# Delta rule on one core: 16-row blocks joined to 32 by batched products, sums of squares token-major, and a new order of every engine over five units

## The diff under test

- **Inverse.** Each 32 x 32 block is now cut into two 16 x 16 blocks: 128 blocks on 128 partitions. POOL alone eliminates the two 8 x 8 halves of each (6 rows, 12 instructions a set); DVE joins 8 to 16 (`join8`, two products and two sums a set) and 16 to 32 (`join16`, four and four), each a product of up to 1024 columns and a sum over its last axis. Between the two joins the blocks move between partitions by four DMAs (`move16`). `load_n` is 4 DMAs instead of 1, `store_x` 8 instead of 2, `load_xd` 6 instead of 5; their contiguous runs are 16 floats (64 bytes) or 8 floats instead of 4 KB in `load_n` and `store_x`. `n_d`, `x_d` and `y_d` stay in device memory; `x_d` and `y_d` are filled with zeros once at the start, 2 DMAs.
- **Sums of squares.** `sum_squares` puts tokens on partitions directly: 8 matmuls with 2 columns each. `save_sums` and `turn_sums` are gone, and `turn_k` no longer waits for `lengths`.
- **Order.** A slot serves five units, `c0` to `c4`, each one slot behind the one before; every engine's row is new. With it some waits are other than before.

```diff
-L1A_SPLIT = 12
-    BLOCKS = 2 * TPB * HG * 4
+    PAIRS = 2 * TPB * HG * 4
+    HALF = PAIRS
...
+                        for t in range(2):
+                            own, diag = slice(HALF * t, HALF * (t + 1)), slice(B16 * t, B16 * (t + 1))
+                            sp.dma_start(en[own, :, :], every[:, diag, diag]).then_inc(n_loaded, 16)
+                            sp.dma_start(m21[own, :, :], every[:, 0:B16, B16:B32]).then_inc(n_loaded, 16)
+
+                    def move16(e):
+                        sp.wait_ge(ev_step, sets(e) * EV + EV16)
+                        for t in range(2):
+                            own = slice(HALF * t, HALF * (t + 1))
+                            sp.dma_start(x11[own, :, :], ex[0:HALF, :, B8 * t:B8 * (t + 1)]).then_inc(moved, 16)
+                            sp.dma_start(x22[own, :, :], ex[HALF:2 * HALF, :, :]).then_inc(moved, 16)
...
+                    def slot(c0, c1, c2, c3, c4):
+                        on_set(c2, store_x)
+                        on(c1, store_n, 0)
+                        on(c1, store_n, 1)
+                        on_set(c1, load_n)
+                        on(c3, load_xd, 0)
+                        on(c3, refill_xv, 1)
+                        on(c3, refill_xv, 0)
+                        on_set(c1, move16)
+                        on(c3, load_xd, 1)
+                        on(c0, refill_xa)
...
+                        for u in U:
+                            for r in range(2):
+                                for k in range(2):
+                                    at = N + ((u * 2 + r) * 2 + k) * 2
+                                    last = nc.tensor.matmul(px[:, at:at + 2], th[:, r, k, u * P:(u + 1) * P], g.c("half_sel")[:, 0:2],
+                                                            start=True, stop=True)
...
-                    def save_sums(a):
-                        act.wait_ge(sums_ready, num(a) + 1)
-                        nc.scalar.copy(sq_sums[:, :], px[:, 0:N]).then_inc(sums_saved, 1)
...
+                        nc.vector.tensor_tensor(tmp, left, right, ALU.mult).then_inc(ev_step, 1)
+                        dve.wait_ge(ev_step, done + 1)
+                        nc.vector.tensor_reduce(to, tmp, AX.X, ALU.add).then_inc(ev_step, 1)
...
+                    def slot(c0, c1, c2, c3, c4):
+                        on(c1, begin_mixT, 1)
+                        on(c4, add_read)
```

599 lines of the change are left out of this document (262 added, 337 removed).

## The program it belongs to

```python
q = _causal_conv_silu(x @ w_q, conv_q); k = _causal_conv_silu(x @ w_k, conv_k); v = _causal_conv_silu(x @ w_v, conv_v)
beta = jax.nn.sigmoid(x @ w_b) * 2.0
g = -jnp.exp(A_log) * jax.nn.softplus(x @ w_a + dt_bias)
q = _l2norm(q); k = _l2norm(k)                       # per head, over 64 columns

def step(S, inp):                                    # scanned over the tokens, per sequence and head
    q_t, k_t, v_t, g_t, b_t = inp
    S = S * jnp.exp(g_t)[..., None, None]
    mem = jnp.einsum('bhk,bhkv->bhv', k_t, S)
    delta = (v_t - mem) * b_t[..., None]
    S = S + jnp.einsum('bhk,bhv->bhkv', k_t, delta)
    return S, jnp.einsum('bhk,bhkv->bhv', q_t * scale, S)

rms = o * lax.rsqrt(jnp.mean(o * o, axis=-1, keepdims=True) + EPS)
y = rms * norm_w * jax.nn.silu(x @ w_g)
x = x + y.reshape(Bx, Tx, VDIM) @ w_out
```

## Baseline

| | us |
|---|---|
| median of 3 runs (lowest 7679.3, highest 7691.58) | 7685.26 |
| the profiled execution, its own time | 7679.02 |
| its span | 7677.2 |
| delta rule, main stage in that span (1173 to 4607) | 3434 |
| four slots in it (one sequence, 2524.66 to 2736.31) | 211.65 |

### Its profile

How to read it: one execution, slowest core, us unless ns; L and a number is a source line. 1 busy time by engine, 2 the same in 40 slices (tenths; PEclk the granted TensorE clock), 3 DMA queues, 4 the chain that set the end, 5 groups by cost and what they waited for, 6 DMA issues and landing times. The chain is left out here.

```text
span 7677.2 us, 114380 instructions
## 1 busy us (share of the span) xinstructions
PE 5610.0 (73%) x35294; PEld 3642.6 (47%) x35294; DVE 4594.3 (60%) x14434; ACT 2349.1 (31%) x5453; POOL 1933.1 (25%) x2665
## 2 busy tenths in 40 slices
PE   6759985777777777777777776997897989200389
PEld 3438872444444444444444455885465544100344
DVE  8676655666665566655666645665587520699621
ACT  2323332323223323233232322332275222300222
POOL 0001113444444444444444431110021000011100
PEclk8779986877777777778777877998998999655699
DMA  0000010100000000000000001000000000200000
GB/s 20 4 30 14 16 52 24 19 18 15 18 15 18 18 16 18 15 19 18 18 16 18 15 15 36 16 16 11 2 1 11 0 16 0 76 0 0 22 16 11
DMA packets 254243, 131.28 MB, mean 17 GB/s; under 512 B 219192, under 2 KB 239560, under 8 KB 251600
## 3 DMA queue, kind: packets, MB, share of 16 engines
q1 hardware_dynamic: 253904, 127.00, 6.4%
HBM read 88.11 MB, written 38.80 MB: 17 GB/s over the span
## 5 line engine op out<-in xcount | busy, mean ns | idle before, releaser
L1701 PE MATMUL l1a_m_bv<-l1a_vfold,l1a_m_xv 128*128 128x512 f32 x1024 | 512.5, 623 | 0.0
L3391 PE MATMUL l3a_h_mix<-l3a_w,l3a_h_oT 128*128 128x128 f32 x64 | 16.5, 440 | 573.8 <-DMA l3a_h_oT<-l3a_o 564.7
L2139 DVE TENSOR_TENSOR l1a_m_tmp_v<-l1a_m_en,l1a_m_ex 64x168 f32<-64x168 f32 (+13 forms) x960 | 384.2, 400 | 27.6 <-POOL l1a_m_ex L1985 2.5
L915 POOL TENSOR_TENSOR l1f_a_prob<-l1f_a_prob,l1f_a_den 128x520 f32<-128x520 f32 x128 | 135.3, 1057 | 1039.0 <-DVE l1f_a_den L981 1039.0
L1729 PE MATMUL l1a_m_bm<-const,l1a_m_O 128*128 128x128 f32 x512 | 114.0, 362 | 362.5 <-POOL l1a_m_O L1978 362.3
L2143 DVE TENSOR_TENSOR l1a_m_ex<-l1a_m_ex,l1a_m_tmp_v 64x168 f32<-64x168 f32 (+13 forms) x960 | 358.0, 373 | 33.0
L2162 DVE SCALAR_TENSOR_TENSOR l1a_m_R<-l1a_m_bt,l1a_fallen,l1a_m_R 128x128 f32<-128x128 f32 x256 | 72.1, 344 | 480.4 <-PE l1a_m_bg L1689 480.4
L2072 DVE SCALAR_TENSOR_TENSOR l1a_m_acc<-l1a_m_pa,l1a_w,l1a_m_acc 128x255 f32<-128x255 f32 (+2 forms) x768 | 310.2, 473 | 18.0 <-ACT l1a_m_acc L1806 16.1
L1973 POOL TENSOR_TENSOR l1a_m_ms<-l1a_m_ms,const 128x4 f32<-128x4 f32 x128 | 129.3, 1010 | 731.2 <-DVE l1a_m_ms L2187 728.3
L3349 POOL TENSOR_TENSOR l3a_s_read<-l3a_s_hist,l3a_s_qkv 128x2048 f32<-128x2048 f32 x16 | 88.4, 5524 | 879.9 <-DVEq L3328 539.6
L1729 PEld LDWEIGHTS l1a_m_bm<-const,l1a_m_O 128*128 128x128 f32 x512 | 73.2, 180 | 492.3 <-POOL l1a_m_O L1978 492.2
(11 more groups left out here) (505 smaller groups left out, 15554.6 us busy)
## 6 DMA issues: line engine op xcount, KB each, us to landing
l1f_a_places<-l1f_place SPq DMA_DIRECT2D x32, 512.0 KB, 3.6
l1f_w<-in_w_l1f SPq DMA_DIRECT2D x2, 4172.0 KB
l1a_n<-l1a_m_nT SPq DMA_DIRECT2D x512, 16.0 KB, 1.5
l1a_m_en<-l1a_n SPq DMA_DIRECT2D x32, 256.0 KB, 3.9
l1a_x<-l1a_m_ex SPq DMA_DIRECT2D x32, 256.0 KB, 2.9
l1a_y<-l1a_m_exT SPq DMA_DIRECT2D x32, 256.0 KB, 2.9
l1a_m_Xd<-l1a_x SPq DMA_DIRECT2D x128, 64.0 KB, 2.0
l1a_m_Y<-l1a_y SPq DMA_DIRECT2D x512, 16.0 KB, 1.8
```

The source lines that it names most:

```text
L915: nc.gpsimd.tensor_tensor(prob[s][:, :, :, :].rearrange("p a c k -> p (a c) k"), prob[s][:, :, :, :].rearrange("p a c k -> p (a c) k"), de ...
L1701: last = nc.tensor.matmul(bv[:, :], xv[u][:, j:j + P], vfold[:, i, j, :], start=(j == 0), stop=(j == PAD))
L2139: nc.vector.tensor_tensor(new, en[:, j, j + 1:B32].unsqueeze(2).broadcast_to([BLOCKS, low, n]), ex[:, j, 0:n].unsqueeze(1).broadcast_to([B ...
```

## Measured

Run time went down by 4.3%.

The changed kernel takes 7356.79 us (median of 4 runs, 7350.05 to 7371.56) against 7688.42 us before (7679.3 to 7692.82): a ratio of 0.9573, 95% interval 0.9555 to 0.959. So 332 us were won of 628 expected, and the question is where the other half stayed.

A forecast was written before the change was run, and what follows sets the result against it. Engine-to-engine waits, PE busiest, were taken as the bound. A slot was 36.4 + 0.5 + 1.0 + 4.25 us, 2 more with a set (mean 43.15); 60 slots plus 220 us fill and drain led to 7060 us, range 6770 to 7430.

The forecast's parts named there:

- the 653 us: PE's waits before `turn_y` (357), `sum_squares` (160) and `solve_lower` (136); the new order was to leave 1 us a slot.
- 4.25 us of wait before `couple`: PE's forecast wait in every slot for loads of `Xd` and `Y1` queued on SP; lower bound 2.8 us.
- the count: Timing of SP's issues and landings from the last `fade_dots`: `couple` waits 4.1 us in storing slots, 4.4 in loading ones.
- The 0 to 2 us before the second `couple`: Tile 1's loads, behind `move16` in SP's queue, were to land 0 to 2 us after PE asks.
- None of this is on the path as long as PE is.: DVE's joins (11.7 us a set) and POOL's remaining elimination (about 3) were held to run beside PE's work.
- the exclusion of DVE and POOL on operands in SBUF: DVE instructions with two SBUF inputs and POOL ones reading SBUF block each other; 0 to 5.2 us a set.
- the 2 us on a slot with a set: Allowance for DVE and POOL blocking each other and in-order waits behind the joins; bounds 0 and 10 us.
- 5 us idle: PE's forecast idle time in a new slot without a set, against 6.5 before; its half-clock share was kept.
- DVE's chain through the set takes over: Rival: late set loads delay elimination, joins, `move16` and `couple` loads, using DVE's 10 us slack; about 7360 us, chance 0.20.
- the prediction's own signs of being wrong: Set slots 5 us longer, late 64-byte DMAs (8 us), PE work over 39 us, or fill and drain over 330.
- Short runs are dear: Rival: short DMA runs on PE's path cost three times the price taken; about 7780 us, chance 0.07.
- PE's clock holds: Rival: `couple` wait stays at 2.8 us and PE's work falls by 2.4 us; about 6830 us, chance 0.18.

The follow-up runs named there:

- e1: The changed kernel with SP issuing the six loads for `couple` of tile 0 ahead of the stores of `nT`; 7221 us.
- e2: e1 with the four stores of the diagonal blocks also issued a slot earlier, at the end of the slot that joins the set; 7060 us.
- e4: The changed kernel with the joins' products and sums an eighth as wide, all waits and DMAs kept; 7103 us.
- e9: e8 with the first sums of both joins written turned, so three products read neighbouring elements in both operands; 6898 us.
- e6: e2 with the joins' six products reading both operands with neighbouring elements innermost, widths, waits and DMAs kept; 6987 us.
- e8: e2 with separate waits for `Xd` and `Y1`, the values' tile 0 reload issued earlier, and POOL's second-tile gating ahead of its masking of `mixT`; 6944 us.
- e10: The changed kernel with four of the eight `sum_squares` matmuls left out in each slot; 7258 us.
- e5: The changed kernel with the eight stores of the inverses written as contiguous runs of 512 and 1024 bytes instead of 32 and 64; 7366 us.

## Afterwards

### Why the prediction was right, and by how much not

**Right.** The waits before `turn_y` and `sum_squares` are gone and that before `solve_lower` is 33.5 of 136 us: 619 of the 653 us went as told. PE's longest wait moved to `couple`, in every slot, ended by the DMA of `Y1`, because of what SP issues ahead. Sums of the joins: 1.22 and 0.69 us, for 1.23 and 0.67 taken.

**The mis-sized term: 4.25 us of wait before `couple`, measured 435.7/64 = 6.8.** In the storing slot the count gave 4.1, the trace 7.7 (7.5 in the mean). Its start was right (the turned `x21` at -1.9 by the count, -1.7 measured, t = 0 being the end of the last `fade_dots`, 2698.1), so was PE's arrival (6.0; 5.2). Wrong was the issue: 0.435 us was taken from stores of `nT` for DMAs of another shape, which take 0.74 in the mean. With 0.435 the eight stores and the eight of `nT` behind them are issued before the stores have landed, and cost nothing beyond the landing; with 0.74 and 0.48 they end at +8.4, and the loads start at +8.6 instead of +6.1. The step worked out landings by runs and let the issues of the stores pass; e1 and e2, which move only issues, gave 297 us. In the loading slot the count held: 4.4 against 4.1 in the mean, 5.3 and 3.4 in the two slots shown. The 0 to 2 us before the second `couple`, which the text had and the sum lacked, came as 2.1 in the mean.

**The step that failed: "None of this is on the path as long as PE is."** The joins were held to lie beside PE's work because DVE's total is lower than PE's. Two of the four joins to 32 lie between PE's `dots` and SP's stores, and no total shows that; making all joins narrow was worth 254 us (e4), and three shorter products 46 (e9). The prediction had the start of the stores hang on the last join (at -1.9) and still costed the joins' length at nothing: the two sentences don't go together. Their length was too low as well: 15.0 us a set instead of 11.7, all of it products (9.3 for 6.0). The 1.23 us for 1024 columns came from a copy with neighbouring elements, and the elimination's products had them innermost too; none of the rows of before has an innermost step of 8 or 16 elements, and e6 shows that this costs the difference. The Trainium skill's page "SBUF — State Buffer", section "Door 1: The DMA port swizzle (why `[64,N]` ≈ `[32,N]`)", speaks of 16-byte lines and a penalty for every access that moves to a new one. The rows agree: strides of 32 and 64 bytes took 2.03 us, neighbouring elements 1.25. It was not weighed.

**The mechanism that was weighed instead** was the exclusion of DVE and POOL on operands in SBUF. It is there, but beside the joins' products in the changed kernel POOL pays:

```profile
2668.95 1.03 POOL L1966 TENSOR_TENSOR l1a_m_Dl<-l1a_m_Dl,l1a_m_bsc 64x512 f32<-64x512 f32 x1 [2.65 <-PE l1a_m_bs L1683]
2669.95 1.03 POOL L1961 TENSOR_TENSOR l1a_m_R<-l1a_m_R,l1a_m_rk 128x512 f32<-128x512 f32 x1
...
2669.62 1.91 DVE L2053 SCALAR_TENSOR_TENSOR l1a_m_qkT<-l1a_m_th,l1a_m_acc 128x512 f32<-128x512 f32 x1
...
2688.25 1.04 POOL L1944 TENSOR_TENSOR l1a_m_terms<-l1a_m_fade,l1a_m_nbsc 128x512 f32<-128x512 f32 x1 [0.18 <-DVE l1a_m_nbsc L2071]
...
2692.91 2.73 POOL L1944 TENSOR_TENSOR l1a_m_terms<-l1a_m_fade,l1a_m_nbsc 128x512 f32<-128x512 f32 x1 [0.35 <-ACT l1a_m_fade L1833]
```

The last of these rows began beside DVE's product of 2692.72 to 2694.72 and took 1.7 us longer than the one before; the product took its usual 2.00. Where POOL was first, DVE paid: L2053, at 2669.62, began beside two instructions of POOL and took 1.91 us, where 0.69 is its shortest. With other orders of POOL and DVE the products paid as well: the two forms of 1024 columns took 2.29 and 2.37 us in the mean in e8, against 2.03 here. So in the changed kernel the products owed it next to nothing. Of the two reasons given for the 2 us on a slot with a set this one fell; what came there is the 2.1 us before the second `couple`.

**PE's work**: 36.9 forecast, 38.5 measured. The half-clock share was kept as it was, "5 us idle" for 6.5; the idle time is 9.2 us, and 6.8 of it stand before `couple`, ahead of `project_qk` and `project_v` (768 ns a matmul of L1734; 623 before the change). The slots went from 47.7 to 40.2 us in e9, and of these 7.4 us 2.2 are PE's work with nothing taken from it. Sums of squares: 0 to 2.3 us forecast for the new part, and 0.5 net; it took 171.1/64 = 2.7 us a slot, and half of it was worth 99 us (e10).

**The sum.** 4.5 us a slot too few (1.6 of PE's work, 2.9 of waits), 60 slots: 272 us; filling and draining, and what else the stage holds, 3117 - 60 x 47.7 = 256 instead of 220. Together 308 of the stage, against 305 between the profiled execution's 7359.3 and the forecast 7054.

**The rivals.** "DVE's chain through the set takes over" gave 52.15 and 44 us for the two kinds and 7360 in all; measured are 51.8, 43.7 and 7357. (With ten us more in the slot with a set its terms are 54.15 and 42.15; the mean, 48.1, is the same.) That the measured time lies inside the range is owed to this rival, to which 0.20 was given, and not to the forecast's sum; and one of the prediction's own signs of being wrong came, slots with a set longer by 5 us and more (here 8) with PE waiting before the second `couple`. That 7360 was met so closely is luck. Its mechanism is there in part (the second `couple` behind `move16`, the joins on the path), but with DVE's ten us of slack used up it named the wrong cause: DVE idles for PE in that slot (3.6 us before `keep_k`), and what holds PE is the order of steps and SP's issues behind them. The range, from 6770 to 7430, does not follow from its own bounds either (6830 - 70 and 7360 + 110 are 6760 and 7470); the measured time lies inside both. "Short runs are dear" fell with e5. "PE's clock holds" had the condition that the wait stay at 2.8 us; with waits of 4.0 us in all e9 still has 36.3 us of work, where this rival had 34.5.

The rule of the Trainium skill from which that rival was begun ("DMA: Bandwidth & Descriptors", section "Specifications": under 512 bytes a transfer is read, modified and written) can have cost here what e5 took away and no more for these stores: 0.9 us of issuing in eight stores, 0.4 us of landing, and nothing in the time.

### What to carry to other kernels

A part that lies "beside" the fullest engine is off the path only if no step between two of that engine's parts goes through it: follow one unit of work from engine to engine, DMA issues included, before costing a part at nothing by busy totals. A queue of DMAs costs its issues one after another, so put the loads that someone waits for ahead of stores that nobody does, and what is ready early into the slot where it is ready. Price an instruction or a DMA from a row of its own shape and stride, and where none exists take both ends.

### What the runs showed of the hardware

An issue on SP took 0.43 us for the stores of `nT` and the loads of `Xd` and `Y1`, and 0.60 to 0.68 us for most of the stores of the inverses, the loads of the set and the moves, with single ones up to 2.0 us; the stores with runs of 512 and 1024 bytes took 0.50 to 0.60. A VectorE product of fp32 operands in SBUF took some 1.6 times as long with strides of 8 and 16 elements inside: 2.03 us for 1.25 at 1024 columns, 1.07 for 0.69 at 512. It is enough that one operand is so: with the left one packed and only the right one strided 512 columns took the same 1.07 (changed kernel, L2141 at 2690.35), and e9, which packed the right one, took 0.68 there. Beside a VectorE product that began first a GpSimd one took 2.73 us instead of 1.04, and the VectorE one no longer than alone; a VectorE instruction that began beside two of GpSimd's took 1.91 us instead of 0.69. Behind 7.7 us without a matmul TensorE's granted clock was 0.50 (2711 to 2718, changed kernel), and the same four matmuls took 2.08 us instead of 1.03.
